# Order of the last three pipeline steps in a wavelet, attention and expert kernel: ranks and plan ahead of the queries, choice ahead of the division, early tiles ahead of the last projection

## The diff under test

No instruction is added or taken away except waits; the order in each engine's queue is another. In every step the choice of expert (five small VectorE operations) comes directly behind the residual and ahead of the division. In step 7 the ranks, totals and the early plan come ahead of the attention flip. In step 8 the ranks get a bank of their own and come first, and early tiles run ahead of the last projection. On GpSimd, tile 0 is stored behind step 8's scatter, and tile 1 ahead of step 9's scatter.

```diff
# GpSimd
+                if not prev and old:
+                    tile(1, 1, 0)
                 if old:
                     pool.wait_ge(S["pos_ready"], s - 1)
                     pool.wait_ge(S["shift2_ready"], s - 1)
...
+                if old and prev and not now:
+                    tile(0, 0, 0)
-                if not prev and old:
-                    tile(0, 0, 0)
-                    tile(1, 1, 0)
# ScalarE
+                if old and prev and not now:
+                    tile(-4, 4, -1)
+                    tile(-3, 5, -1)
+                    tile(-2, 6, -1)
+                if old and prev and not now:
+                    second_std(s - 2, a)
                 if prev:
                     attention_hi(s - 1, n)
-                if old:
+                if old and now:
                     second_std(s - 2, a)
-                if old and prev and not now:
-                    tile(-4, 4, -1)
-                    tile(-3, 5, -1)
...
                 if prev and not now:
-                    tile(-2, 6, -1)
-                if prev and not now:
                     tile(-1, 7, -1)
+                    tile(0, 0, 0)
                 if not prev and old:
-                    tile(0, 0, 0)
                     tile(1, 1, 0)
+                    second_std(s - 2, a)
# VectorE
+                if old and now and not nxt:
+                    places(s, a, rank_early)
+                    plan_ends(EARLY, const("base"), -HALF, total_early, 1)
+                if prev and not now:
+                    tile(-2, 6, -1)
+                    second_rstd_shift(s - 2, a)
+                    places(s, a, rank_last)
                 if prev:
                     attention_lo(s - 1, n)
-                if old and prev:
+                if old and now:
                     second_rstd_shift(s - 2, a)
-                if prev and not now:
-                    places(s, a, rank_late)
...
+                if prev and not now:
+                    tile(-1, 7, -1)
+                    tile(0, 0, 0)
                 if prev:
                     residual(s - 1, n, turn)
-                    if not now:
-                        choose(s - 1, n)
-                        second_stats(s - 1, n)
+                    choose(s - 1, n)
                 if prev and not now:
-                    tile(-2, 6, -1)
+                    second_stats(s - 1, n)
...
                 if prev:
                     if now:
                         second_stats(s - 1, n)
-                        choose(s - 1, n)
...
                     second_rstd_shift(s - 2, a)
                     places(s, a, rank_late)
-                    tile(-1, 7, -1)
-                    tile(0, 0, 0)
                     plan_ends(TILES - EARLY, begin[:, :], HALF, total_late, 2)
                     tile(1, 1, 0)
# TensorE
-                    elif not now:
+                    elif now:
+                        pe.wait_ge(S["h_ready"], s + 1)
                         pe.wait_ge(S["h2_ready"], s - 1)
                         pe.wait_ge(S["score_ready"], s - 1)
+                        ranks(s, a, rank_early)
+                        totals(a, total_early)
+                        pe.wait_ge(S["att_ready"], s)
+                        keys_values(s, a, 1, b5, b2)
+                        pe.wait_ge(S["place_ready"], s - 1)
+                        pe.wait_ge(S["plan_step"], 2)
+                    else:
+                        pe.wait_ge(S["h2_ready"], s - 1)
+                        pe.wait_ge(S["score_ready"], s - 1)
+                        ranks(s, a, rank_last)
+                        tile(-3, 5, -1)
+                        tile(-2, 6, -1)
                     attention_flip(s - 1, n)
                 if old and prev and not now:
-                    ranks(s, a, rank_late)
+                    pe.wait_ge(S["plan_ready"], 1)
+                    offsets[RING - 1:] = fetch(pe, 1, w_off[0:1, WLEAD:WLEAD + 1], (E - 1) * C)
+                    tile(-1, 7, -1)
...
                 if prev and not now:
-                    tile(-3, 5, -1)
-                    tile(-2, 6, -1)
+                    tile(0, 0, 0)
```

More of the change, by code:

```diff
@@ L175, in audio_tower @@
         turned, product = (b3, b4), (b5[:, 0:C], b6[:, 0:C])
-        rank_early, rank_late = b1[:, RANK:RANK + TT * E], b7[:, 0:TT * E]
+        rank_early, rank_last, rank_late = b1[:, RANK:RANK + TT * E], b2[:, RANK:RANK + TT * E], b7[:, 0:TT * E]
         total_early, total_late = b0[:, RANK:RANK + E], b2[:, RANK:RANK + E]
@@ L464, in step @@
                     nc.scalar.activation(h[n][:, :], conv_flat[:, 0:TT * C], ACT.Copy).then_inc(S["h_ready"], 1)
-                if prev:
-                    attention_hi(s - 1, n)
-                if old:
-                    second_std(s - 2, a)
                 if old and prev and not now:
@@ L472, in step @@
                     tile(-3, 5, -1)
+                    tile(-2, 6, -1)
+                if old and prev and not now:
+                    second_std(s - 2, a)
+                if prev:
+                    attention_hi(s - 1, n)
+                if old and now:
+                    second_std(s - 2, a)
                 if now:
@@ L726, in step @@
                     token_scores(s, a)
-                if old and now:
+                if old and now and nxt:
                     places(s, a, rank_early)
-                    if not nxt:
-                        plan_ends(EARLY, const("base"), -HALF, total_early, 1)
+                if old and now and not nxt:
+                    plan_jumps(const("base"))
+                    plan_rows(EARLY)
+                    plan_early_offsets()
                 if isinstance(s, int) and s == 1:
@@ L972, in step @@
                 if now and not (isinstance(s, int) and s == 0):
[L974 to L977, removed]
                     pe.wait_ge(S["xT_lo_ready"], s + 1)
@@ L982, in step @@
                         pe.wait_ge(S["h_ready"], s + 2)
-                    elif not now:
+                    elif now:
+                        pe.wait_ge(S["h_ready"], s + 1)
                         pe.wait_ge(S["h2_ready"], s - 1)
                         pe.wait_ge(S["score_ready"], s - 1)
+                        ranks(s, a, rank_early)
[10 more added lines that the diff above has]
+                        tile(-2, 6, -1)
                     attention_flip(s - 1, n)
                 if old and prev and not now:
-                    ranks(s, a, rank_late)
+                    pe.wait_ge(S["plan_ready"], 1)
+                    offsets[RING - 1:] = fetch(pe, 1, w_off[0:1, WLEAD:WLEAD + 1], (E - 1) * C)
+                    tile(-1, 7, -1)
                 if now and not (isinstance(s, int) and s == 0):
-                    keys_values(s, a, 1, b5, b2)
+                    if nxt:
+                        keys_values(s, a, 1, b5, b2)
                     keys_values(s, a, 2, b6, b7)
@@ L997, in step @@
                     queries(s, a, 1, b3)
-                    if old:
+                    if old and nxt:
                         pe.wait_ge(S["attT_lo_ready"], KC * s)
                         ranks(s, a, rank_early)
-                        if not nxt:
-                            totals(a, total_early)
                     pe.wait_ge(S["kv_ready"], TT * s + TT)
@@ L1014, in step @@
                 if prev:
-                    if old and now:
+                    if old and (nxt or not now):
                         pe.wait_ge(S["place_ready"], s - 1)
-                        if not nxt:
-                            pe.wait_ge(S["plan_step"], 2)
                     project(s - 1, n)
@@ L1050, in step @@
                     totals(a, total_late)
[L1051 to L1054, removed]
                     tile(1, 1, 0)
```

## The computation

```python
x = x                                            # (16, 750, 256) f32
for _ in range(2):                               # 8-tap wavelet low pass, stride 2
    h = conv_stride2(pad(x), taps); x = h        # 750 -> 378 -> 192 tokens
z = layernorm(h)                                 # attention with 32 heads of 8
q, k, v = relu(z @ qkv_weight.T)
vk = einsum('bnhe,bnhd->bhed', [v, 1], k)
a = einsum('bhed,bnhd->bnhe', vk, q)
h = h + (a[..., :8] / (a[..., 8:] + 1e-15)) @ proj_weight.T + proj_bias
z = layernorm(h)                                 # 3072 tokens, 8 experts, one each
chosen = argmax(z @ gate_w.T, axis=-1)
return h + z + expert_w[chosen] @ z
```

## Baseline

| | |
|---|---|
| median of 3 runs | 204.17 us |
| profiled execution: own time, span | 205.46 us, 203.6 us |
| PE busy | 171.5 us (84%) |
| DVE busy | 129.4 us (64%) |
| ACT busy | 86.8 us (43%) |
| POOL busy | 89.7 us (44%) |
| mean granted TensorE clock | 0.952 |

### Its profile

One profiled execution on the slowest core, in us unless ns is written; L12 is line 12 of the kernel. 1 busy time (PEld: TensorE's weight loads), 2 busy tenths in 40 slices (PEclk: granted clock), 3 DMA queues, 4 the chain that ended last, 5 costly groups with the idle time before them and its releaser, 6 DMA issues.

```text
span 203.6 us, 5202 instructions
## 1 busy us (share of the span) xinstructions
PE 171.5 (84%) x1790; PEld 146.4 (72%) x1791; DVE 129.4 (64%) x460; ACT 86.8 (43%) x177; POOL 89.7 (44%) x132
## 2 busy tenths in 40 slices
PE   7887989999999989999999998993558799899200
PEld 4435866996996967997997997982548479799100
DVE  0146049569739957847847938779558998688200
ACT  2041537632762721641641731712235478796000
POOL 8212153008127518118128127141334777777770
PEclk9999999999999999999999999999576999999955
DMA  5999997029922812632002002002521567764210
GB/s 156 320 355 382 218 337 248 2 55 377 335 73 72 278 37 78 184 130 81 0 0 78 0 0 78 0 29 83 178 78 36 175 195 226 224 187 139 79 47 0
DMA packets 22410, 28.26 MB, mean 139 GB/s; under 512 B 2223, under 2 KB 20215, under 8 KB 22136
## 3 DMA queue, kind: packets, MB, share of 16 engines
q1 hardware_dynamic: 19752, 21.69, 35.4%
q0 software_dynamic: 2640, 6.34, 8.5%
HBM read 20.62 MB, written 8.31 MB: 142 GB/s over the span
## 4 chain that ended last, share of the span: by engine, by line
PE 59%; DVE 18%; issue 6%; DMA 6%; POOL 3%; ACT 2%; SPq 2%; POOLq 1%; DVEq 0%; ACTq 0%
PE ps L866 37%; PE ps L842 7%; DMA wprojb_sb<-in_wprojb_dram 4%; PE ps L1038 4%; DVE stats L529 3%; POOL out_dram L396 3%; PE ps L922 2%; PE ps L1035 2%; PE ps L1068 2%; PE ps L904 2%; PE ps L1010 2%; DVE att L561 2%; DMA xb<-sorted_rows 2%; DVE xb L808 1%; DVE rden L558 1%
## 5 line engine op out<-in xcount | busy, mean ns | idle before, releaser
L368 POOL DMA_INDIRECT sorted_rows<-row,pos x24 | 24.1, 1002 | 42.7 <-DVE pos L616 32.1
L396 POOL DMA_INDIRECT out_dram<-xb,token x31 | 30.2, 973 | 10.0 <-issue 7.0
L866 PE MATMUL ps<-wqkg_hi,xT_hi 128*128 128x264 f32 (+1 forms) x96 | 28.6, 298 | 1.4 <-DVE xT_lo L760 1.4
L382 POOL TENSOR_TENSOR hb<-h,bias_bc 128x256 f32<-128x256 f32 x24 | 16.9, 739 | 25.9 <-DVE row L581 14.5
L866 PE MATMUL ps<-wqkg_hi,xT_lo 128*128 128x264 f32 (+1 forms) x96 | 27.2, 283 | 0.0
L866 PE MATMUL ps<-wqkg_lo,xT_hi 128*128 128x264 f32 (+1 forms) x96 | 27.2, 283 | 0.0
L866 PE MATMUL ps<-wexp_hi,xT_hi 128*128 x62 | 20.9, 336 | 1.3 <-DVE xb L808 1.1
L866 PEld LDWEIGHTS ps<-wqkg_hi,xT_hi 128*128 128x128 f32 x96 | 18.1, 189 | 4.5 <-issue 4.5
L842 PE MATMUL ps<-xb,filt 128*32 128x256 f32 x320 | 19.5, 382 | 1.9 <-DMA xb<-in_x_dram 1.9
L513 ACT ACTIVATE sxn<-xb 128x256 f32<-128x256 f32 x31 | 18.4, 595 | 2.4 <-DMA xb<-sorted_rows 2.3
L866 PEld LDWEIGHTS ps<-wqkg_lo,xT_hi 128*128 128x128 f32 x96 | 18.2, 189 | 0.0
(11 more groups left out here) (156 smaller groups left out, 438.7 us busy)
## 6 DMA issues: line engine op xcount, KB each, us to landing
xb<-in_x_dram SPq DMA_DIRECT2D x16, 640.0 KB, 7.6
xb<-sorted_rows SPq DMA_DIRECT2D x31, 129.5 KB, 2.6
xb<-in_x_dram SPq DMA_DIRECT2D x8, 256.0 KB, 5.1
wexp<-in_wexpT_dram SPq DMA_DIRECT2D x2, 1024.0 KB, 7.2
sorted_rows<-zero_row SPq DMA_DIRECT2D x1, 1036.0 KB, 13.6
wqkg<-in_wqkgT_dram SPq DMA_DIRECT2D x2, 388.0 KB, 3.8
out_dram<-xb,token POOLq DMA_INDIRECT x31, 3.1
sorted_rows<-row,pos POOLq DMA_INDIRECT x24, 2.7
```

The source lines that it names most:

```text
L368: pool.indirect_dma_start(sorted_rows, bass.IndirectOffsetOnAxis(ap=pos[a][:, t:t + 1], axis=0), row[a][:, t, :], None, bounds_check=E * R ...
L382: ins = nc.gpsimd.tensor_tensor(hb[n][:, t * C:(t + 1) * C], h[n][:, t * C:(t + 1) * C], bias_bc[:, :], ALU.add)
L396: pool.indirect_dma_start(out_rows, bass.IndirectOffsetOnAxis(ap=token[u][:, 0:1], axis=0), y[u], None, bounds_check=NTOK - 1, oob_is_err= ...
L866: ins = nc.tensor.matmul(o, lhsT[l](k), rhs[r](k), start=i == 0, stop=i == len(terms) - 1)
```

## Timing with the edit

New time over old: 1.0172, so slower.

The changed kernel took 207.59 us, the median of 4 runs (206.67 to 208.52), against 203.95 us (203.49 to 204.52) before: ratio 1.0172, interval 1.0127 to 1.0218. It is slower, by 1.3 to 2.2%. The four runs fall in two pairs, 206.67 and 206.87, and 208.32 and 208.52; the profiled one (206.67 us, span 204.9 us) is of the lower pair. In the medians further down every execution is counted; their ratios leave out two that fell in the chip's slower state, one of 210.93 us with step 7 in its old order and one of 206.58 us with tile 1 finished early.

The account below looks back on a forecast made before the run. GpSimd's closing train of scatters and stores was taken to set the end, by its start plus its slots. Terms -1.7 + 2.6 + 0.8 = +1.7 us, less a chance of more clock, gave 205.4 us, range 202.6 to 207.6.

Parts of the forecast that it names:

- a chance that more of the clock would come back: Last projection at full clock throughout, early rows sooner: last residual near 147.5, time about 202.8 us; faster overall given 0.32.
- one slot less in the train: GpSimd's queue at the end: tile 0's store moves into idle time, saving one slot, -1.3 us.
- gaps in the train: GpSimd's final scatters and stores: the small stalls between them go, about 0.4 us gained.
- train begins later behind the last residual: GpSimd begins with tile 1's store, finished behind places and plan: 8.3 us after the residual against 5.65, +2.6 us.
- last residual later: Steps 7 and 8: delays of flip and low part, less clock regained in the last projection, net +0.8 us.
- the train of stores as the limit: GpSimd at the end: three scatters and 31 stores, one per 1.28 us; time is their start plus slots.
- the low part of the last attention: Step 8: tile work now ahead of the last flip and this part, expected about 1.8 us later than 143.93.
- step 7's new order: Flip waits for the early plan, ScalarE's key and value evictions stand behind it: +1.3 us for pair 7's attention.
- the steady steps' slack: Steady steps: TensorE has hardly an idle moment, so the choice ahead of the division only uses VectorE's slack.
- part of the clock comes back: Last projection, 4.5 us at half clock: more TensorE work ahead gives back up to 2 us, likely 1.

## Looking back

### Why the prediction was right on the direction and on where the stores begin, and short on the size

The forecast was 205.4 us against the 204.17 then on record, so 1.2 us slower, with a range up to 207.6; measured were 207.59 against 203.95, so 3.64 us slower. That the time still lies in the range, by 0.01 us, is luck. The terms of the prediction add up to +1.7 us, and it took 0.5 off for a chance that more of the clock would come back.

**The main cause.** The change puts the store of tile 1 ahead of the last scatter in GpSimd's queue, and VectorE finishes tile 1 behind the places and the plan of that step. So the scatter, whose positions are ready at 153.27 us, begins at 157.88. With only that store put back behind the scatter, the changed kernel took 203.58 us in place of 207.59 (ratio to the kernel before 0.9986, interval 0.9958 to 1.0014). With the stores of tiles 0 and 1 put ahead of the scatter and nothing else changed, the kernel before took 207.88 in place of 204.11 (1.0200, 1.0181 to 1.0220). Taken away, the loss goes; added alone, a loss of that size comes. And with VectorE finishing tile 1 ahead of the plan, the order of GpSimd's queue left as changed, the changed kernel took 204.26 us (0.9996, 0.9965 to 1.0028).

**How the bill adds up.** Near the end GpSimd issues scatters and stores one behind another, one per 1.28 us, and the last store of this train sets the end. In the profiled executions it starts at 197.87 before and at 199.07 after. Before, the train begins with the scatter at 155.12 and has 34 slots; 155.12 + 33 x 1.277 = 197.26, so 0.61 us are gaps. After, it begins with the store of tile 1 at 156.60 and has 33; 156.60 + 32 x 1.277 = 197.46, so 1.61 us are gaps. The profiled execution of the kernel before is 1.42 us late from its start on: its residual of pair 5, ahead of steps 7 and 8, begins at 122.69 against 121.27. With equal starts the terms are these:

| term, us | forecast | measured |
|---|---|---|
| one slot less in the train | -1.3 | -1.28 |
| gaps in the train | -0.4 | +1.00 |
| train begins later behind the last residual | +2.6 | +2.46 |
| last residual later | +0.8 | +0.44 |
| sum | +1.7 | +2.62 |

**Right: the train of stores as the limit, and where it begins.** The prediction said that the train would begin 8.3 us after the last residual in place of 5.65, because of the store of tile 1. It began 8.11 us after (156.60 - 148.49).

**Right: one slot less.** Tile 0's store goes out at 149.50 into idle time, worth 1.28 us.

**Wrong: the small gaps of the train were to go, -0.4 us.** They grew by 1.0 us. This is the mis-sized term. The prediction counted the scatter only as a slot; it is also what the rows of the 20 late tiles wait for. It lands at 163, the rows at 166.7, and TensorE is idle for 3.13 us. It comes back at half clock: the mean granted clock is 0.66 from 165 to 170 and 0.65 from 170 to 175, where the kernel before had 1.00 in both. One tile then takes TensorE 1.71 us (0.43 for the turn, 1.28 for the products), and three stores, at 171.35, 173.06 and 174.77, come at that pace; at full clock a tile takes 0.93 (0.22 and 0.71), less than a slot of 1.28. So the wait, and the half clock behind it, cost the train 0.68 us in front of the first of these stores and 0.43 us in front of each of the other two. With the scatter back in front, the idle time was 0.27 us, and the gaps of the train 0.22 us: 195.30 - (154.22 + 32 x 1.277). Of the 3.77 us by which its last store started earlier, 2.38 are the earlier start and 1.39 the gaps. The Trainium skill, in "TensorE: Matmul & The Clock Gate", section "What's actually happening", says that the clock gate goes by how busy TensorE has been. The trace agrees with it, since the products are at half pace behind a stretch in which TensorE was idle for 3.13 us.

**Near in sum, wrong in its parts: steps 7 and 8.** The prediction had the last residual 0.8 us later, net. From the residual of pair 5 to the last one it is 26.78 us before and 27.22 after, +0.44. It had the low part of the last attention (the remainder that VectorE splits off for TensorE) 1.8 us late, and it is 2.1 us late with equal starts (144.62 - 143.93 + 1.42). But it blamed step 7's new order for 1.3 us: the flip of the attention behind the plan, the evictions of keys and values behind the flip. The attention of pair 7 is indeed late, its division ending 18.00 us after the residual of pair 5 before (140.69 - 122.69) and 19.98 us after it now (141.25 - 121.27). But with step 7 back in its old order that distance was still 20.25 us (141.83 - 121.58). Up to there that kernel differs from the kernel before only in the choice of expert being ahead of the split and the division, so the two microseconds go to the choice. It stands on VectorE once in front of the split that TensorE's keys and values wait for in step 7, where it takes 1.7 us (122.35 to 124.08), and once in front of pair 7's division, where it takes 1.0 us (138.13 to 139.17). In the steady steps it costs nothing, as forecast: step 6's residual follows step 5's by 15.20 us after and 15.21 before. In step 7 no wavelet products of a next pair cover it, and TensorE's wait for the split is 1.39 us long, against 0.16 before. The step that failed is the one that took the steady steps' slack for granted in step 7.

**Right: part of the clock comes back.** From the first product of the last projection to the residual it takes 2.68 us after (145.81 to 148.49) and 4.46 before (145.01 to 149.47), 1.8 us less; about 1 had been put in. The early tiles ahead of it run in the part at half clock, their products at 0.41 us each, and the clock rises as the projection begins, whose products then take 0.28 us. Before, the projection itself stood in that part, at 0.42 us a product.

**Step 7's order may be a gain once step 8 is changed.** Undone alone, it made the kernel no faster (209.98 against 207.59 us in the medians), and its profiled execution was slower by 3.0 us, 2.7 with equal starts. There the first early rows are scaled 2 us later (143.01 against 141.02), and with tiles ahead of the last flip these rows set the pace of step 8. The intervals of the two kernels overlap (1.0174 to 1.0321 and 1.0127 to 1.0218), so the gain isn't shown.

**What stays open.** The medians are 3.64 us apart, and the traces account for 2.6 with equal starts. The changed kernel's four runs fall in two pairs 1.6 us apart, and only one of the lower pair was profiled; what the higher pair adds was not seen. No run isolates the choice ahead of the division by itself, its 2 us are read from the distances above.

### What to carry to other kernels

In an in-order queue, an instruction put ahead of another lends it its wait: before filling an idle slot ahead of a critical transfer, look when the filler's own input is finished on the other engine's queue, not only how long it takes to issue. Here a store of 1.28 us left a scatter waiting for 4.6 us behind its positions, where 0.9 had been usual. When an issue-bound train sets the end, count its slots and its start, and then ask of each member who waits for its landing. And slack that the steady steps show has to be looked for again in the last step, where the next item's work no longer covers it.

### What the runs showed of the hardware

- One indirect DMA of up to 128 rows of about 1 KB occupies GpSimd's queue for 1.28 us (0.97 busy, 0.30 between), scatter and store alike, and in the kernel before the last 28 stores keep that pace without a gap (163.37 to 197.87 us). The Trainium skill, in "DMA: Bandwidth & Descriptors", section "SWDGE vs HWDGE vs iDMA", says that for GpSimd's DMAs a core runs software that computes the descriptors. The trace agrees in that the slots lie one behind another on GpSimd.
- A wait of 3.13 us of TensorE in the tiles (164.28 to 167.41 us) is paid for twice: the six products of one tile still took 1.28 us at 170.5 and at 172.2 us, at the lower level of 1.2 GHz, and 0.71 us from 173.75 on, at the higher of 2.4 GHz.
